# Expert layers of a mixture of experts: second-layer products of one expert issued in turn with first-layer products of the next, one activation buffer, weights refilled by quarters

## Chip, core and metric

One core of a Trainium2 chip runs the whole program. The metric is the device time of one execution in microseconds (us). TensorE is "PE" in the profile (its weight loads "PEld"), VectorE "DVE", ScalarE "ACT", GpSimd "POOL", SyncE "SP"; SP issues most of the transfers.

## What is computed

A graph attention layer over 2048 nodes of 512 features, added to its input, and then a mixture of 8 experts. The change touches only the experts, which in the reference are:

```python
expert_in = expert_in.at[expert_idx, pos_c].add(x_flat * keep[:, None])   # 8 experts, 256 slots each, 512 features
hidden = jax.nn.gelu(jnp.einsum('ecd,edf->ecf', expert_in, w1))           # first layer, 512 -> 2048
expert_out = jnp.einsum('ecf,efd->ecd', hidden, w2)                       # second layer, 2048 -> 512
y = expert_out[expert_idx, pos_c] * (gate * keep)[:, None]
```

The result is added to the output of the attention layer. Everything is float32.

## The kernel before

The attention part and the routing run first and end with a scatter of the 2048 rows into the slots of their experts in DRAM. Then the experts follow one after the other, in the function `expert(e, k, more)`, which exists once for each engine. Engines are synchronised by counting semaphores only; the order of work on each engine is the order in which the code is written.

Every float32 product is made of three products in the faster float32 format of TensorE (`F32R`): each operand is split into a high part (a copy in that format, made by ACT) and a low part (raw minus high, made by DVE), and high·high, high·low and low·high are summed in PSUM (`product`, L928 to L931).

For one expert (E = 8 experts, C = 256 slots, FT = 16 tiles of 128 hidden features, GP = 8 pairs of them, called groups here):

- **First layer.** 16 tiles x 4 chunks of the 512 inputs x 3 parts = 192 matmuls of 256 columns: `w1` is the stationary operand, the transposed slots `xT_hi`/`xT_lo` stream. One group (two tiles, 24 matmuls) fills one of the PSUM banks 0 to 3. After a group PE counts up `h_product`; ACT applies gelu twice (L577, into `h_raw` and `h_hi`), DVE subtracts (L891, `h_lo`, in the same memory as `h_raw`) and counts up `h_ready`.
- **Second layer.** 16 tiles x 2 halves of the slots x 3 parts = 96 matmuls of 512 columns: `h` is stationary, `w2` streams. They accumulate in PSUM banks 4 and 5 over the whole layer. At the end DVE evacuates each bank (L904: times the gate, plus the residual, into `y`), counts up `y_ready`, and POOL scatters `y` to the output (L463).
- **Turning the next expert's slots.** Between the two layers PE transposes the next expert's normalised slots (`turn_slots`, L925, 8 transposes), ACT and DVE split them into `xT_hi`/`xT_lo`, which have two buffers.
- **Weights.** 8 MB for each expert, in 1 MB pieces `w1_0` to `w1_3` and `w2_0` to `w2_3`, one buffer each (raw and low part share memory). SP refills a piece of `w1` when the groups that use it are through, and one of `w2` when `w2_used` says so. ACT splits a `w2` piece after every other group of the same expert's first layer, and the four `w1` pieces of the next expert in one row after the last group; DVE follows (L878).

The line that makes PE wait for the evacuated banks stands ahead of the first product of the second layer (L1071); between it and the end of the previous second layer lies the whole first layer of an expert:

```python
for c in range(CT):
    if f == 0:
        wait(pe, y_ready, (e - 1) * CT + c + 1)
```

Of the kernel before, what the change touches and what calls it, by code (L numbers as in the profile page):

```python
# [46 lines left out]
P = 128  # L47
# [55 lines left out]
def gnn_moe(nc, x, adj, W_seq, a1, a2, W_out, b_out, router_w, w1, w2, out):  # L103
# [10 lines left out]
    WC = 4  # L114
# [8 lines left out]
    NT, NM = 11, 8  # L123
    assert len(ACT_TILES) % NT == 0 and T % NM == 0
# [4 lines left out]
    with ExitStack() as ctx:  # L129
# [129 lines left out]
        slot_rows = [after("slot_rows0", [P, ROW], F32)]  # L259
        slot_rows += [after(f"slot_rows{k}", [P, ROW], F32) for k in range(1, 2 * CT)]  # L260
        slot_xn = [after(f"slot_xn{k}", [P, D], F32) for k in range(CT)]
        y = [after(f"y{k}", [P, D], F32) for k in range(CT)]
        assert cursor[0] <= W_BASE, (cursor[0], W_BASE)

# [39 lines left out]
        w_hi_ready, w_ready, w2_used = sem("w_hi_ready"), sem("w_ready"), sem("w2_used")  # L304
        xT_hi_ready, h_hi_ready = sem("xT_hi_ready"), sem("h_hi_ready")
        slot_in = [sem(f"slot_in{k}") for k in range(2)]
# [23 lines left out]
        assert GROUPS[0].stop <= ROUTE_0 - 6  # L330

# [4 lines left out]
        def _(sp):  # L336
# [57 lines left out]
            def load_slots(e, k):  # L394
                for c in range(CT):
                    wait(sp, y_out[c], 16 * (e - 1))
                for c in range(CT):
                    sp.dma_start(slot_rows[CT * k + c][:], slots_dram[bass.ds(e * C + c * P, P), :]).then_inc(slot_in[k], 16)
            sp.wait_ge(scattered, 16 * T)
            load_slots(0, 0)  # L400
            load_slots(1, 1)

            def refill(e, k, more=True):
                for c in range(WC):
                    sp.wait_ge(h_product, (e - 1) * GP + (c + 1) * (GP // WC))
                    load_w1(e, c)
                for c in range(WC):
                    if c < WC - 1:
                        sp.wait_ge(w2_used, (e - 1) * (WC - 1) + c + 1)
                    else:  # L410
                        sp.wait_ge(y_product, e * CT)
                    load_w2(e, c)
                if more:
                    load_slots(e + 1, 1 - k)
            refill(1, 1)
            with sp.Fori(1, E // 2 - 1) as i:
                refill(i * 2, 0)
                refill(i * 2 + 1, 1)
            refill(E - 2, 0)
            refill(E - 1, 1, more=False)  # L420
# [4 lines left out]
        def _(pool):  # L425
# [33 lines left out]
            for e in range(E):  # L459
                for c in range(CT):  # L460
                    n = e * CT + c
                    pool.wait_ge(y_ready, n + 1)
                    pool.indirect_dma_start(out, bass.IndirectOffsetOnAxis(slot_rows[n % (2 * CT)][:].bitcast(U32)[:, D + 1:D + 2], 0),  # L463
                                            y[c][:], None, bounds_check=N - 1, oob_is_err=False).then_inc(y_out[c], 16)
# [5 lines left out]
        def _(act):  # L470
# [91 lines left out]
            def turn_slots(e, k):  # L562
                for c in range(CT):
                    act.wait_ge(sx_turned, e * CT + c + 1)
                    act.activation(xT_hi[k][:, :, c * P:(c + 1) * P],
                                   ps[:, 6 + c, :].rearrange("p (a b) -> p a b", b=P), ACT.Copy).then_inc(xT_hi_ready, 1)

            def first_part(hi, raw, loaded, e):
                act.wait_ge(loaded, e * 16 + 16)
                act.activation(hi[:], raw[:], ACT.Copy).then_inc(w_hi_ready, 1)  # L570

            def expert(e, k, more):
                for g in range(GP):

                    act.wait_ge(h_product, e * GP + g + 1)
                    for dst in (h_raw, h_hi):
                        ins = act.activation(dst[:, 2 * g:2 * g + 2, :].rearrange("p a b -> p (a b)"), ps[:, g % 4, :], ACT.Gelu_apprx_tanh)  # L577
                    ins.then_inc(h_hi_ready, 1)
                    if g % 2 == 0:
                        first_part(w2_hi[g // 2], w2_raw[g // 2], w2_in[g // 2], e)  # L580
                if more:
                    turn_slots(e + 1, 1 - k)
                    for c in range(WC):
                        first_part(w1_hi[c], w1_raw[c], w1_in[c], e + 1)
            for c in range(WC):
                first_part(w1_hi[c], w1_raw[c], w1_in[c], 0)
            turn_slots(0, 0)
            expert(0, 0, True)
            expert(1, 1, True)
            with act.Fori(1, E // 2 - 1) as i:  # L590
                expert(i * 2, 0, True)
                expert(i * 2 + 1, 1, True)
            expert(E - 2, 0, True)
            expert(E - 1, 1, False)
# [3 lines left out]
        def _(dve):  # L598
# [270 lines left out]
            def norm_slots(e, k):  # L869
                dve.wait_ge(slot_in[k], (e // 2 + 1) * 16 * CT if isinstance(e, int) else (e - k) * 8 * CT + 16 * CT)  # L870
                for c in range(CT):
                    wait(dve, sx_turned, (e - 1) * CT + c + 1)
                    r = slot_rows[CT * k + c]
                    dve.tensor_scalar(slot_xn[c][:], r[:, 0:D], r[:, D + 2:D + 3], r[:, D + 3:D + 4], ALU.subtract, ALU.mult).then_inc(sx_ready, 1)

            def second_part(lo, raw, hi, count):
                dve.wait_ge(w_hi_ready, count)
                dve.tensor_tensor(lo[:], raw[:], hi[:].bitcast(F32), ALU.subtract).then_inc(w_ready, 1)  # L878

            def turn_slots(e, k):  # L880
                for c in range(CT):
                    s = slice(c * P, (c + 1) * P)
                    dve.wait_ge(xT_hi_ready, e * CT + c + 1)
                    dve.tensor_tensor(xT_lo[k][:, :, s], ps[:, 6 + c, :].rearrange("p (a b) -> p a b", b=P),  # L884
                                      xT_hi[k][:, :, s].bitcast(F32), ALU.subtract).then_inc(xT_ready, 1)

            def expert(e, k, more):
                for g in range(GP):
                    pair = slice(2 * g, 2 * g + 2)
                    dve.wait_ge(h_hi_ready, e * GP + g + 1)  # L890
                    dve.tensor_tensor(h_lo[:, pair, :], h_raw[:, pair, :], h_hi[:, pair, :].bitcast(F32), ALU.subtract).then_inc(h_ready, 1)  # L891
                    if g % 2 == 0:
                        second_part(w2_lo[g // 2], w2_raw[g // 2], w2_hi[g // 2], e * 2 * WC + WC + g // 2 + 1)
                    if g == 3 and more:
                        norm_slots(e + 1, 1 - k)
                if more:
                    turn_slots(e + 1, 1 - k)
                    for c in range(WC):
                        second_part(w1_lo[c], w1_raw[c], w1_hi[c], (e + 1) * 2 * WC + c + 1)
                for c in range(CT):  # L900
                    dve.wait_ge(y_product, e * CT + c + 1)
                    wait(dve, y_out[c], e * 16)
                    r = slot_rows[CT * k + c]
                    dve.scalar_tensor_tensor(out=y[c][:], in0=ps[:, 4 + c, :], scalar=r[:, D:D + 1], in1=r[:, 0:D],  # L904
                                             op0=ALU.mult, op1=ALU.add).then_inc(y_ready, 1)
            for c in range(WC):
                second_part(w1_lo[c], w1_raw[c], w1_hi[c], c + 1)
            norm_slots(0, 0)
            turn_slots(0, 0)
            expert(0, 0, True)  # L910
            expert(1, 1, True)
            with dve.Fori(1, E // 2 - 1) as i:
                expert(i * 2, 0, True)
                expert(i * 2 + 1, 1, True)
            expert(E - 2, 0, True)
            expert(E - 1, 1, False)
# [3 lines left out]
        def _(pe):  # L920
# [127 lines left out]
            def expert(e, k, more):  # L1048
                pe.wait_ge(xT_ready, e * CT + CT)
                for g in range(GP):  # L1050
                    c = g * WC // GP
                    if g % (GP // WC) == 0:
                        pe.wait_ge(w_ready, e * 2 * WC + c + 1)
                    wait(pe, h_ready, e * GP + g - 3)
                    for f in range(2 * g, 2 * g + 2):
                        cols = slice((f - c * FC) * P, (f - c * FC + 1) * P)
                        for d in range(DK):
                            ins = product(ps[:, g % 4, (f % 2) * C:(f % 2 + 1) * C], w1_hi[c][:, d, cols], w1_lo[c][:, d, cols],
                                          xT_hi[k][:, d, :], xT_lo[k][:, d, :], f % 2 == 0 and d == 0, d == DK - 1)
                    ins.then_inc(h_product, 1)  # L1060
                if more:
                    turn_slots(e + 1)
                for f in range(FT):
                    w = f // FC
                    if f % FC == 0:
                        pe.wait_ge(w_ready, e * 2 * WC + WC + w + 1)
                    if f % 2 == 0:
                        pe.wait_ge(h_ready, e * GP + f // 2 + 1)
                    for c in range(CT):
                        if f == 0:  # L1070
                            wait(pe, y_ready, (e - 1) * CT + c + 1)  # L1071
# [38 lines left out]
```

## Time and profile before

| | us |
|---|---|
| median of 3 runs | 1049.76 (1049.07 to 1051.13) |
| span of the profiled execution | 1049.9 |
| from the first matmul of expert 0 to the evacuation of the last output | 671.4 to 1042.4 |
| PE busy | 931.5 (89%) |
| DVE busy | 741.6 (71%) |
| ACT busy | 668.2 (64%) |

The profiled execution has no time of its own other than its span; that and the median of the three runs are 0.1 us apart. Busy shares are means over the span: in the graph attention part DVE and PE share the limit, in the expert part the shares of DVE and ACT are lower than the table's. A matmul's listed duration is longer than its slot, since matmuls overlap in the array: what one costs is read from start to start.

### The profile page before, as it was taken

How to read it: one execution, taken by the hardware profiler on the slowest of the kernel's cores; microseconds unless marked ns; L12 is line 12 of the kernel's file. 1: busy time of each engine (PE TensorE's matmuls, PEld its weight loads, DVE VectorE, ACT ScalarE, POOL GpSimd, SP SyncE). 2: the span in 40 equal slices, each digit the busy share in tenths (PEclk: the TensorE clock that was granted, in tenths of full speed). 3: DMA queues.
4: the chain of work that ended last, by engine and by line, in shares of the span. 5: the costliest groups of instructions: out<-in, count | busy, mean ns of one | idle time of the engine just before them, and what ended most of it. 6: DMA issues, size and time to landing. Idle time of an engine off the chain costs nothing.

```text
span 1049.9 us, 28209 instructions
## 1 busy us (share of the span) xinstructions
PE 931.5 (89%) x11695; PEld 858.1 (82%) x11695; DVE 741.6 (71%) x1058; ACT 668.2 (64%) x611; POOL 45.4 (4%) x55
## 2 busy tenths in 40 slices
PE   1998598989898989897989982499999999999997
PEld 1997598989898989897965652499898989989895
DVE  6996699797979797978748886273655647364550
ACT  4695799797979797979624554273554737364460
POOL 3000000000000000000000005100000000000000
PEclk9899699999999989998989995699999999999999
DMA  6686211111111111112036116355575756556510
GB/s 252 245 297 210 86 43 44 42 44 42 44 43 43 43 43 43 43 43 93 2 133 269 51 60 232 106 183 196 205 239 165 239 178 219 200 200 221 179 61 13
DMA packets 54206, 133.70 MB, mean 127 GB/s; under 512 B 3890, under 2 KB 3890, under 8 KB 49984
## 3 DMA queue, kind: packets, MB, share of 16 engines
q1 hardware_dynamic: 51536, 124.25, 34.0%
q0 software_dynamic: 2560, 7.75, 1.9%
q8 instruction: 97, 1.59, 0.6%
q14 instruction: 13, 0.11, 0.0%
HBM read 115.69 MB, written 16.97 MB: 126 GB/s over the span
## 4 chain that ended last, share of the span: by engine, by line
PE 87%; DVE 5%; issue 2%; DMA 2%; POOL 1%; ACT 1%; SPq 0%; DVEq 0%; POOLq 0%; ACTq 0%
PE ps L930 40%; PE ps L990 23%; PE ps L994 13%; PE ps L1009 5%; PE ps L925 3%; POOL slots_dram L455 1%; PE ps L945 1%; PE ps L1015 1%; DVE above L745 1%; DVE mask L761 1%; ACT both L512 1%; DVE w_times_a L322 1%; DMA router_sb<-in_L_ffn_router_w_dram 1%; DVE w_score L632 1%; DMA a_row<-s1T_dram 0%
## 5 line engine op out<-in xcount | busy, mean ns | idle before, releaser
L990 PE MATMUL ps<-tables,mask 128*128 128x132 f16 x4096 | 387.0, 224 | 41.0 <-DVE mask L761 38.8
L990 PEld LDWEIGHTS ps<-tables,mask 128*128 128x128 fp8e4 x4096 | 382.1, 101 | 43.5 <-issue 43.5
L994 PE MATMUL ps<-tables,adjT 128*128 128x66 f16 x4096 | 386.6, 199 | 0.0
L994 PEld LDWEIGHTS ps<-tables,adjT 128*128 128x128 fp8e4 x4096 | 379.2, 99 | 0.0
L521 ACT ACTIVATE relu<-a_row,steep_now 128x2048 fp8e4<-128x2048 f32 x176 | 334.9, 1990 | 5.7 <-DMA a_row<-s1T_dram 4.8
L878 DVE TENSOR_TENSOR w_lo<-w_raw,w_hi 128x2048 fp32r<-128x2048 f32 x64 | 144.4, 2287 | 36.9 <-ACT w_hi L570 36.9
L930 PE MATMUL ps<-xT_hi,w_hi 128*128 128x256 f32 x512 | 145.9, 285 | 1.4 <-DVE xT_lo L884 1.4
L930 PE MATMUL ps<-xT_hi,w_lo 128*128 128x256 f32 x512 | 146.2, 286 | 0.0
L930 PE MATMUL ps<-xT_lo,w_hi 128*128 128x256 f32 x512 | 145.4, 284 | 0.0
L577 ACT ACTIVATE h_raw<-ps 128x512 f32<-128x512 f32 x64 | 38.3, 598 | 165.1 <-PE ps L930 165.1
L761 DVE TENSOR_TENSOR mask<-relu,adjT 128x512 int32<-128x512 int32 x176 | 119.0, 683 | 7.0 <-ACT relu L521 4.1
L570 ACT ACTIVATE w_hi<-w_raw 128x2048 fp32r<-128x2048 f32 x64 | 120.1, 1925 | 0.0
L745 DVE TENSOR_SCALAR above<-a_row,neg_b 128x2048 uint8<-128x2048 f32 x80 | 102.3, 1278 | 0.0
L930 PE MATMUL ps<-w_hi,h_hi 128*128 128x512 f32 x256 | 101.6, 397 | 0.0
L930 PE MATMUL ps<-w_hi,h_lo 128*128 128x512 f32 x256 | 101.1, 395 | 0.0
L930 PE MATMUL ps<-w_lo,h_hi 128*128 128x512 f32 x256 | 101.0, 395 | 0.0
L930 PEld LDWEIGHTS ps<-xT_hi,w_hi 128*128 128x128 f32 x512 | 97.9, 191 | 2.1 <-DVE xT_lo L884 1.8
L930 PEld LDWEIGHTS ps<-xT_lo,w_hi 128*128 128x128 f32 x512 | 97.8, 191 | 0.3
L930 PEld LDWEIGHTS ps<-xT_hi,w_lo 128*128 128x128 f32 x512 | 97.5, 190 | 0.0
L891 DVE TENSOR_TENSOR h_lo<-h_raw,h_hi 128x512 fp32r<-128x512 f32 x64 | 44.0, 688 | 47.7 <-ACT h_hi L577 47.3
L904 DVE SCALAR_TENSOR_TENSOR y<-ps,slot_rows 128x512 f32<-128x512 f32 x16 | 11.4, 748 | 85.9 <-PE ps L930 85.9
L512 ACT ACTIVATE both<-ps 128x528 f32<-128x528 f32 x32 | 19.4, 609 | 67.7 <-PE ps L994 67.7
(155 smaller groups left out, 1172.4 us busy)
## 6 DMA issues: line engine op xcount, KB each, us to landing
w_raw<-in_L_ffn_w_dram SPq DMA_DIRECT2D x64, 1024.0 KB, 5.3
adj_in<-in_adj_dram SPq DMA_DIRECT2D x16, 1024.0 KB, 4.9
a_row<-s1T_dram SPq DMA_DIRECT2D x16, 1024.0 KB, 4.7
slots_dram<-slot_init SPq DMA_DIRECT2D x1, 4128.0 KB, 16.9
slot_rows<-slots_dram SPq DMA_DIRECT2D x16, 258.0 KB, 2.9
x_in<-in_x_dram SPq DMA_DIRECT2D x16, 256.0 KB, 4.9
rows<-in_x_dram SPq DMA_DIRECT2D x4, 1024.0 KB, 9.9
out_dram<-rows SPq DMA_DIRECT2D x16, 256.0 KB, 2.0
```

Of the source, the lines that this page charges most:

```text
L521: act.activation(relus[n % NT][:], a_row[k][:], ACT.Relu, scale=STEEP, bias=steep_now[:, k, j:j + 1], saturate=False).then_inc(relu_ready, 1)
L570: act.activation(hi[:], raw[:], ACT.Copy).then_inc(w_hi_ready, 1)
L577: ins = act.activation(dst[:, 2 * g:2 * g + 2, :].rearrange("p a b -> p (a b)"), ps[:, g % 4, :], ACT.Gelu_apprx_tanh)
L745: dve.tensor_scalar(above[d][:], a_row[k][:], neg_b[:, bass.ds(h, 1), j:j + 1].rearrange("p o q -> p (o q)"), EDGE, ALU.is_gt, ALU.mult).t ...
L761: dve.tensor_tensor(masks[j % NM][:].bitcast(I32), source[:].bitcast(I32), adjT[:, j, :].bitcast(I32), ALU.bitwise_and).then_inc(mask_read ...
L878: dve.tensor_tensor(lo[:], raw[:], hi[:].bitcast(F32), ALU.subtract).then_inc(w_ready, 1)
L891: dve.tensor_tensor(h_lo[:, pair, :], h_raw[:, pair, :], h_hi[:, pair, :].bitcast(F32), ALU.subtract).then_inc(h_ready, 1)
L925: ins = pe.transpose(ps[:, dst_bank, d * P:(d + 1) * P], src[:, d * P:(d + 1) * P], ident[:])
L930: ins = pe.matmul(dst, a, b, start=first and n == 0, stop=last and n == 2, skip_group_check=True)
L990: ins = pe.matmul(node_ps[:, n, 0:2 * VC], masks[j % NM][:, cols].bitcast(F8), tb[:, j, 0:2 * VC], start=(j == 0 and n % 2 == 0), stop=Fal ...
L994: ins = pe.matmul(node_ps[:, n, 0:2 * VC].rearrange("p (b c) -> p b c", b=2)[:, :, DC:VC], adjT[:, j, cols].bitcast(F8), tb[:, j, 2 * VC:3 ...
L1009: ins = pe.matmul(ps[:, 2 + k, :], headsT[k][:, d, :], wout_sb[:, d, :], start=(d == 0), stop=(d == DK - 1))
```

## The change

`expert` becomes `phase(e)`, for e = -1 to 7, without the rolled loop. Phase e holds the second layer of expert e and the first layer of expert e+1. On PE the two are issued in turn: one second-layer matmul, then two of the first layer, 12 and 24 in a group. In the first group of phases 0 to 6, 12 matmuls of the first layer go ahead. The hidden activations keep their one buffer: group g of the next expert overwrites the tiles that the second layer read in the same group. The next expert's slots (now e+2) are turned after group 4 of a phase, with three sets of slot rows instead of two, whose room comes from placing `y` over two tensors that are no longer in use. SP refills quarter c of both weights (`w2` of e+1, `w1` of e+2) once groups 2c and 2c+1 of phase e are through, and `splits(e, c)` tells ACT and DVE which quarters to split after each even group.

```diff
+        def splits(e, c):
+            if e < 0:
+                yield 2, 0, c
+            elif c < 2 and e > 0:
+                yield 2, e, c + 2
+            elif c >= 2 and e + 1 < E:
+                yield 2, e + 1, c - 2
+            to = e + 1 if c < 2 else e + 2
+            if 0 < to < E:
+                yield 1, to, c + 2 if c < 2 else c - 2
...
+            def refill(e):
+                if SETS <= e + 2 < E:
+                    load_slots(e + 2)
                 for c in range(WC):
...
+                    sp.wait_ge(h_product, (e + 1) * GP + (c + 1) * QP)
+                    if e >= 0:
+                        load_w2(e + 1, c)
+                    if e + 2 < E:
+                        load_w1(e + 2, c)
...
+            def phase(e):
                 for g in range(GP):
...
+                    if e + 1 < E:
+                        pair = slice(2 * g, 2 * g + 2)
+                        dve.wait_ge(h_hi_ready, (e + 1) * GP + g + 1)
+                        dve.tensor_tensor(h_lo[:, pair, :], h_raw[:, pair, :], h_hi[:, pair, :].bitcast(F32), ALU.subtract).then_inc(h_ready, 1)
+                    c = g // QP
+                    if g % QP == 0:
+                        for m, at_e, at_c in splits(e, c):
+                            (w1_second if m == 1 else w2_second)(at_e, at_c)
+                    if g == GP // 2 - 1 and e + 2 < E:
+                        norm_slots(e + 2)
+                    if g == GP // 2 and e + 2 < E:
+                        turn_slots(e + 2)
+                if e >= 0:
+                    for c in range(CT):
+                        dve.wait_ge(y_product, e * CT + c + 1)
+                        wait(dve, y_out[c], e * 16)
+                        r = slot_rows[CT * (e % SETS) + c]
+                        dve.scalar_tensor_tensor(out=y[c][:], in0=ps[:, 4 + c, :], scalar=r[:, D:D + 1], in1=r[:, 0:D],
+                                                 op0=ALU.mult, op1=ALU.add).then_inc(y_ready, 1)
...
+            def into_y(e, f, n):
+                c, part = n // 3, n % 3
+                if f == 0 and part == 0:
+                    wait(pe, y_ready, (e - 1) * CT + c + 1)
...
+            def phase(e):
+                first, second = e + 1 < E, e >= 0
+                if first:
+                    pe.wait_ge(xT_ready, (e + 2) * CT)
                 for g in range(GP):
...
+                    late = first and second and g == 0
+                    if late:
+                        for n in range(3 * DK):
+                            into_h(e + 1, 0, n)
+                    for n in range(6 * CT):
+                        if second:
+                            into_y(e, 2 * g + n // (3 * CT), n % (3 * CT))
+                        if first:
+                            for m in range(1 if late else 2):
+                                i = n + 3 * DK if late else 2 * n + m
+                                ins = into_h(e + 1, 2 * g + i // (3 * DK), i % (3 * DK))
+                    if first:
+                        ins.then_inc(h_product, 1)
+                    if g == GP // 2 and e + 2 < E:
+                        turn_slots(e + 2)
```

On PE, before, the end of the turning of the slots and the start of a second layer (experts 5 to 6; the number behind a tile's name is that of its buffer):

```order
L925 MATMUL ps<-ident_49,slot_xn0_202 128x128 [waits xT_ready,sx_ready]
...
L925 MATMUL ps<-ident_49,slot_xn1_203 128x128 [waits xT_ready,sx_ready]
...
L930 MATMUL ps<-w2_0_hi_169,h_hi_197 128x512 [waits y_ready,h_ready,w_ready]
...
L930 MATMUL ps<-w2_0_hi_169,h_hi_197 128x512 [waits y_ready]
...
L930 MATMUL ps<-w2_0_hi_169,h_hi_197 128x512 [waits h_ready]
```

On PE, now, the boundary between phase 0 and phase 1: the last two matmuls of phase 0, the twelve that go ahead (in part), and the start of the turn-taking:

```order
L1059 MATMUL ps<-xT_hi1_192,w1_3_lo_189 128x256
L1059 MATMUL ps<-xT_hi0_191,w1_0_hi_181 128x256 [waits w2_ready,h_ready,w1_ready,xT_ready]
...
L1059 MATMUL ps<-xT_hi0_191,w1_0_lo_180 128x256
L1067 MATMUL ps<-w2_0_hi_169,h_hi_197 128x512 [waits y_ready]
L1059 MATMUL ps<-xT_hi0_191,w1_0_hi_181 128x256
L1067 MATMUL ps<-w2_0_lo_168,h_hi_197 128x512
L1059 MATMUL ps<-xT_lo0_193,w1_0_hi_181 128x256
L1067 MATMUL ps<-w2_0_hi_169,h_lo_196 128x512
L1059 MATMUL ps<-xT_hi0_191,w1_0_lo_180 128x256
L1067 MATMUL ps<-w2_0_hi_169,h_hi_197 128x512 [waits y_ready]
```

The wait for `y_ready` used to stand a whole first layer behind the end of the previous second layer; it now stands twelve matmuls of 256 columns behind it.

On DVE, before, the end of an expert: the last hidden tiles, the next slots, the four quarters of the next `w1`, and the evacuation of the output:

```order
L891 TENSOR_TENSOR h_lo_196<-h_raw_195,h_hi_197 128x512 [waits h_hi_ready]
L884 TENSOR_TENSOR xT_lo1_194<-ps,xT_hi1_192 128x4x128 [waits xT_hi_ready] x2
L878 TENSOR_TENSOR w1_0_lo_180<-w1_0_raw_179,w1_0_hi_181 128x2048 [waits w_hi_ready]
L878 TENSOR_TENSOR w1_1_lo_183<-w1_1_raw_182,w1_1_hi_184 128x2048 [waits w_hi_ready]
L878 TENSOR_TENSOR w1_2_lo_186<-w1_2_raw_185,w1_2_hi_187 128x2048 [waits w_hi_ready]
L878 TENSOR_TENSOR w1_3_lo_189<-w1_3_raw_188,w1_3_hi_190 128x2048 [waits w_hi_ready]
L904 SCALAR_TENSOR_TENSOR y0_204<-ps,slot_rows0_198 128x512 [waits y_out0,y_product]
L904 SCALAR_TENSOR_TENSOR y1_205<-ps,slot_rows1_199 128x512 [waits y_out1,y_product]
```

On DVE, now, the end of a phase (from group 4 on):

```order
L903 TENSOR_TENSOR h_lo_196<-h_raw_195,h_hi_197 128x512 [waits h_hi_ready]
L889 TENSOR_TENSOR w2_0_lo_168<-w2_0_raw_167,w2_0_hi_169 128x2048 [waits w2_hi_ready]
L885 TENSOR_TENSOR w1_0_lo_180<-w1_0_raw_179,w1_0_hi_181 128x2048 [waits w1_hi_ready]
L895 TENSOR_TENSOR xT_lo1_194<-ps,xT_hi1_192 128x4x128 [waits xT_hi_ready] x2
L903 TENSOR_TENSOR h_lo_196<-h_raw_195,h_hi_197 128x512 [waits h_hi_ready] x2
L889 TENSOR_TENSOR w2_1_lo_171<-w2_1_raw_170,w2_1_hi_172 128x2048 [waits w2_hi_ready]
L885 TENSOR_TENSOR w1_1_lo_183<-w1_1_raw_182,w1_1_hi_184 128x2048 [waits w1_hi_ready]
L903 TENSOR_TENSOR h_lo_196<-h_raw_195,h_hi_197 128x512 [waits h_hi_ready]
L917 SCALAR_TENSOR_TENSOR y0_206<-ps,slot_rows4_202 128x512 [waits y_out0,y_product]
L917 SCALAR_TENSOR_TENSOR y1_207<-ps,slot_rows5_203 128x512 [waits y_out1,y_product]
```

The evacuation of the output now follows the low part of the phase's last hidden group, and two weight quarters stand one group ahead of that.

## Rows read from the trace of the kernel before

**Rows 1.** The page, busy time of each engine.

```profile
PE 931.5 (89%) x11695; PEld 858.1 (82%) x11695; DVE 741.6 (71%) x1058; ACT 668.2 (64%) x611; POOL 45.4 (4%) x55
```

**Rows 2.** Chain that ended last, by time: start us, us, what.

```profile
671.41 25.19 PE ps L930 x192
...
697.47 45.11 PE ps L930 x288
...
974.59 67.75 PE ps L930 x384
1042.36 0.76 DVE y L904
```

**Rows 3.** Experts' window: length, busy of PE, PEld, DVE, ACT, POOL, PEclk, DMA, GB/s.

```profile
671.41:1042.36 370.95, 370.91 (x2360) 336.63 (x2360) 201.86 (x167) 184.53 (x203) 13.62 (x14) 0.99 0.53 177
```

**Rows 4.** Timeline of PE: start us, us, engine line op; expert 0 and one full expert.

```profile
671.79 0.41 PE L930 MATMUL ps<-xT_lo,w_hi 128*128 128x256 f32 x1
672.00 0.41 PE L930 MATMUL ps<-xT_hi,w_lo 128*128 128x256 f32 x1
...
858.06 0.28 PE L930 MATMUL ps<-xT_hi,w_hi 128*128 128x256 f32 x1
...
881.10 1.04 PE L925 MATMUL ps<-ident,slot_xn 128*128 128x128 f32 x8
881.90 0.48 PE L930 MATMUL ps<-w_hi,h_hi 128*128 128x512 f32 x1
...
904.27 0.28 PE L930 MATMUL ps<-xT_hi,w_hi 128*128 128x256 f32 x1
```

**Rows 5.** Timeline, a group's last matmul and what ACT does after it.

```profile
878.10 0.28 PE L930 MATMUL ps<-xT_hi,w_lo 128*128 128x256 f32 x1
...
878.42 0.60 ACT L577 ACTIVATE h_raw<-ps 128x512 f32<-128x512 f32 x1 [1.79 <-PE ps L930]
879.39 1.92 ACT L570 ACTIVATE w_hi<-w_raw 128x2048 fp32r<-128x2048 f32 x1
```

**Rows 6.** Timeline of DVE: hidden tiles, a weight quarter, hidden tiles.

```profile
879.54 0.69 DVE L891 TENSOR_TENSOR h_lo<-h_raw,h_hi 128x512 fp32r<-128x512 f32 x1 [1.06 <-ACT h_hi L577]
881.35 2.29 DVE L878 TENSOR_TENSOR w_lo<-w_raw,w_hi 128x2048 fp32r<-128x2048 f32 x1 [1.11 <-ACT w_hi L570]
883.56 0.68 DVE L891 TENSOR_TENSOR h_lo<-h_raw,h_hi 128x512 fp32r<-128x512 f32 x1
```

**Rows 7.** Timeline of the end: last matmuls of bank 4, then evacuations.

```profile
1041.22 0.40 PE L930 MATMUL ps<-w_hi,h_lo 128*128 128x512 f32 x1
...
1041.66 1.45 DVE L904 SCALAR_TENSOR_TENSOR y<-ps,slot_rows 128x512 f32<-128x512 f32 x2 [18.77 <-PE ps L930]
```

**Rows 8.** Timeline in expert 0: PE late in group 4, DVE then.

```profile
687.77 0.28 PE L930 MATMUL ps<-xT_hi,w_lo 128*128 128x256 f32 x1
...
688.13 1.00 DVE L874 TENSOR_SCALAR slot_xn<-slot_rows 128x512 f32<-128x512 f32 x2
```

**Rows 9.** Timeline of PE in the attention heads: two gaps.

```profile
144.52 0.20 PE L994 MATMUL ps<-tables,adjT 128*128 128x66 f16 x1
146.20 0.22 PE L990 MATMUL ps<-tables,mask 128*128 128x132 f16 x1 [1.48 <-DVE both L722]
...
221.35 0.20 PE L994 MATMUL ps<-tables,adjT 128*128 128x66 f16 x1
224.74 0.22 PE L990 MATMUL ps<-tables,mask 128*128 128x132 f16 x1 [3.19 <-DVE mask L761]
```

**Rows 10.** PE by window behind the two gaps: us, busy, PEclk, DMA, GB/s.

```profile
146.20:149.60 3.40, 3.40 (x75) 1.00 0.03 10
...
225.70:229.11 3.41, 3.41 (x46) 0.50 0.00 0
```

**Rows 11.** Timeline of PE in a head; seven pairs of matmuls lie between.

```profile
149.82 0.22 PE L990 MATMUL ps<-tables,mask 128*128 128x132 f16 x1
...
150.46 0.22 PE L990 MATMUL ps<-tables,mask 128*128 128x132 f16 x1
```

**Rows 12.** DMA issues, 660 to 1050 us: KB each, median us to landing.

```profile
w_raw<-in_L_ffn_w_dram SPq DMA_DIRECT2D x56, 1024.0 KB, 5.2
```

More of the change, by code:

```diff
@@ L572, in expert @@
-            def expert(e, k, more):
-                for g in range(GP):
[L575 to L584, printed above, removed]
@@ L585, in _, with w1_first @@
-            for c in range(WC):
[L586 to L594, printed above, removed]
+            def w1_first(e, c):
+                act.wait_ge(w1_in[c], e * 16 + 16)
+                act.activation(w1_hi[c][:], w1_raw[c][:], ACT.Copy).then_inc(w1_hi_ready, 1)
@@ new lines, in w2_first @@
+            def w2_first(e, c):
+                act.wait_ge(w2_in[c], e * 16 + 16)
+                act.activation(w2_hi[c][:], w2_raw[c][:], ACT.Copy).then_inc(w2_hi_ready, 1)
+            def phase(e):
+                for g in range(GP):
+                    if e + 1 < E:
+                        act.wait_ge(h_product, (e + 1) * GP + g + 1)
+                        for dst in (h_raw, h_hi):
+                            ins = act.activation(dst[:, 2 * g:2 * g + 2, :].rearrange("p a b -> p (a b)"), ps[:, g % 4, :], ACT.Gelu_apprx_tanh)
+                        ins.then_inc(h_hi_ready, 1)
+                    c = g // QP
+                    if g % QP == 0:
+                        for m, at_e, at_c in splits(e, c):
+                            (w1_first if m == 1 else w2_first)(at_e, at_c)
+                    if g == GP // 2 and e + 2 < E:
+                        turn_slots(e + 2)
@@ L597, in _ @@
+            for c in range(WC):
+                w1_first(0, c)
+            turn_slots(0)
+            for e in range(-1, E):
+                phase(e)
         @block.vector
@@ L888, in expert @@
+            def phase(e):
                 for g in range(GP):
[L889 to L905, printed above, removed]
@@ L906, in _ @@
-            for c in range(WC):
[L907 to L916, printed above, removed]
+                    if e + 1 < E:
+                        pair = slice(2 * g, 2 * g + 2)
+                        dve.wait_ge(h_hi_ready, (e + 1) * GP + g + 1)
+                        dve.tensor_tensor(h_lo[:, pair, :], h_raw[:, pair, :], h_hi[:, pair, :].bitcast(F32), ALU.subtract).then_inc(h_ready, 1)
@@ L919, in _ @@
+            for c in range(WC):
+                w1_second(0, c)
+            norm_slots(0)
+            turn_slots(0)
+            for e in range(-1, E):
+                phase(e)
         @block.tensor
@@ L1046, in turn_slots @@
                     turn(6 + c, slot_xn[c], sx_turned)
-            def expert(e, k, more):
-                pe.wait_ge(xT_ready, e * CT + CT)
-                for g in range(GP):
[L1051 to L1071, printed above, removed]
-                        s = slice(c * P, (c + 1) * P)
-                        ins = product(ps[:, 4 + c, :], h_hi[:, f, s], h_lo[:, f, s], w2_hi[w][:, f % FC, :], w2_lo[w][:, f % FC, :],
-                                      f == 0, f == FT - 1)
-                        if f == FT - 1:
-                            ins.then_inc(y_product, 1)
-                    if f % FC == FC - 1 and f < FT - 1:
-                        ins.then_inc(w2_used, 1)
@@ new lines, in into_h @@
+            def into_h(e, f, n):
+                d, part = n // 3, n % 3
+                w, cols = f // FC, slice(f % FC * P, (f % FC + 1) * P)
+                return pe.matmul(ps[:, f // 2 % 4, (f % 2) * C:(f % 2 + 1) * C],
+                                 (w1_lo if part == 2 else w1_hi)[w][:, d, cols], (xT_lo if part == 1 else xT_hi)[e % 2][:, d, :],
+                                 start=(f % 2 == 0 and n == 0), stop=(n == 3 * DK - 1), skip_group_check=True)
+            def into_y(e, f, n):
+                c, part = n // 3, n % 3
+                if f == 0 and part == 0:
+                    wait(pe, y_ready, (e - 1) * CT + c + 1)
+                ins = pe.matmul(ps[:, 4 + c, :], (h_lo if part == 2 else h_hi)[:, f, c * P:(c + 1) * P],
+                                (w2_lo if part == 1 else w2_hi)[f // FC][:, f % FC, :],
+                                start=(f == 0 and part == 0), stop=(f == FT - 1 and part == 2), skip_group_check=True)
+                if f == FT - 1 and part == 2:
+                    ins.then_inc(y_product, 1)
@@ L1079, in _ @@
             pe.wait_ge(slots_ready, len(GROUPS))
             turn_slots(0)
-            expert(0, 0, True)
-            expert(1, 1, True)
-            with pe.Fori(1, E // 2 - 1) as i:
-                expert(i * 2, 0, True)
-                expert(i * 2 + 1, 1, True)
-            expert(E - 2, 0, True)
-            expert(E - 1, 1, False)
+            for e in range(-1, E):
+                phase(e)
 _INS = ["x", "adj", "L0_gnn_W_seq", "L0_gnn_a1", "L0_gnn_a2", "L0_gnn_W_out", "L0_gnn_b_out",
```

87 lines of the change are left out of this document (44 added, 43 removed).

## Prediction

> **What bounds the kernel now.** The page comes first: PE is busy for 89% of the span, more than any other engine [rows 1]. The change starts with the experts, so the chain that ended last is read from there: from 671.41 to 1042.36 us it holds nothing but PE, matmuls and eight short transposes between experts [rows 2]. The window over just that stretch confirms it: PE busy 370.91 of 370.95 us, ACT 184.53 and DVE 201.86, the transfers at 0.53 of their share, the clock at 0.99 [rows 3]. So TensorE is never kept waiting here. A new order of its matmuls cannot fill a hole; it can only change what a matmul costs, or make a hole.
>
> What a matmul costs is read from the starts. One expert has 192 matmuls of 256 columns from 858.06 to 881.10, 0.1200 us each, and 96 of 512 columns from 881.90 to 904.27, 0.2330 us each [rows 4]. At TensorE's full 2.4 GHz, one column a cycle would be 0.1067 and 0.2133, so the two kinds stand 13 and 20 ns above their columns. At the lower clock, at the start of expert 0, it is 0.21 us for 256 columns, which is one column a cycle of 1.2 GHz [rows 4].
>
> **The change part by part.**
>
> *Taking turns.* A group of a full phase holds 24 matmuls of 256 columns and 12 of 512: 24 x 0.1200 + 12 x 0.2330 = 5.68 us, and eight groups are 45.4 us, the same as the two layers one after the other. Whether a mixed row keeps these prices no row shows in this format. The nearest is the attention heads, where a matmul of 132 and one of 66 columns alternate: seven pairs from 149.82 to 150.46, 91 ns a pair [rows 11], against 82.5 ns for 198 columns at full clock; 9 ns a pair, for two switches. The bound above is that a mixed pair pays this 9 ns on top of its own excess: 12 pairs of switches a group, 56 groups, 6 us. The bound below is that all of the excess goes: 24 x 13 + 12 x 20 = 0.55 us a group, 31 us over 56. I take no change: the excess is there at both widths, in rows where every neighbour is alike, so nothing shows that it comes from the neighbour.
>
> The Trainium skill weighs against me here. "TensorE: Matmul & The Clock Gate", section "Wait — 56ns, not 53.3ns?", says that back-to-back matmuls are N / 2.4 GHz plus about 2.5 ns apart. That would be 0.109 and 0.216 us, 5.21 us a group. Rows 4 do not bear it out for this format in either layer; if the mixed order brought it about, the sum would come out 26 us lower.
>
> *The wait for the evacuated banks.* This is the main term. PE may not start the second layer of phase e before DVE has evacuated banks 4 and 5 of phase e-1. Before, a first layer of 23 us lay between [rows 4]. Now twelve matmuls do. Set 0 at the start of a phase's last matmul. Without a wait the first second-layer matmul would start at 0.12 + 12 x 0.12 = 1.56. DVE's side: gelu starts 0.32 behind the last matmul's start, the next ACT instruction 1.29, the low part of the hidden tiles (h_lo) 1.44 if DVE is free [rows 5, 6]. But DVE has the weight quarters of group 6 ahead of it. Group 6 ends at -5.68; ACT splits w2 from -4.39 to -2.47 and w1 to -0.55 (1.92 us each [rows 5]); DVE starts w2_lo 0.04 behind, at -2.43; its instructions follow one another 0.08 before the listed end (2.29 us long, 2.21 to the next [rows 6]), so w1_lo starts at -0.22 and h_lo at 1.99. The first evacuation follows 0.61 later, at 2.60; two take 1.45 us and each begins 0.04 behind its matmul's end when DVE is free [rows 7], so one is 0.75, ready at 3.35. PE resumes at 3.39. **Stall: 3.39 - 1.56 = 1.83 us**, at six boundaries (phases 0 to 5 into 1 to 6): 11.0 us. The second bank is ready at 4.05, PE comes to it at 3.39 + 3 x 0.353 = 4.45: no second stall. What is queued behind PE's wait is the whole rest of the phase; ACT and DVE simply get everything later, so nothing of this is won back.
>
> At the boundary of phases 6 and 7 there is no first layer to go ahead, but also no w1 quarter on DVE: h_lo at 1.44, first bank ready at 2.80, PE resumes at 2.84 instead of 0.12. **Stall: 2.72 us.** The boundary into phase 0 has no earlier output to wait for.
>
> *Turning the slots after group 4.* In the full phases DVE has 5.68 us between the end of group 3 and this place and needs under 4. In phase -1 a group lasts only half of that. There DVE normalises the slots from 688.13 on for 1.00 us, after the same instructions as before, while group 4 ends at 687.77 + 0.12 = 687.89 [rows 8]. The second four transposes start at 689.17 at the earliest and take half of the 0.80 that eight take to the next matmul [rows 4]: 689.57 instead of 688.69. **Stall: 0.9 us.** The seven turnings themselves only move.
>
> *Weights.* A 1 MB piece lands 5.2 us after its issue [rows 12]. Two are now issued together, some 10.4 us if the second waits for the first, and ACT takes them up three groups after they are freed, 17 us; PE needs them three groups later again. In phase -1 the groups last 2.9 us, but only w1 is refilled, every 5.8 us. In phase 7 the last quarter is freed at the end of phase 6, is split by some 10 us and is needed at 2.7 + 6 x 2.8 = 19.5. All hidden. If a quarter came late it would stop PE at an even group, and ACT ahead of its gelus with it. SP waits for a scatter of `y` ahead of its refills, but that scatter starts 4 us into the phase and the first refill is due at 11.4. ACT and DVE do the work of before, half of the time idle [rows 3].
>
> *The clock.* A gap of 1.68 us from start to start in the heads left the clock at full, one of 3.39 us was followed by 3.41 us at the low one [rows 9, 10]. The new gaps are 1.95 us (six) and 2.84 us (one). By the nearest row the six leave it alone and the last one does not. A stretch of 3.41 us at the low clock does 3.41 x 0.120 / 0.213 = 1.92 us of work, so it costs 1.5 us. Both ends stay open: none of the seven, 0; all, 10.5 us.
>
> **Sum:** 11.0 + 2.7 + 0.9 + 1.5 = 16.1 us. On the profiled execution's own 1049.9 us that is 1066.0; the median of the runs is 0.1 below it, so **1065.9 us**.
>
> **The rivals.**
>
> 1. *The matmuls get cheaper when mixed.* For it: both kinds have an excess that the columns do not explain, and the head's pair shows that a neighbour may matter. Against it: the excess is there in layers of either width. It is worth up to 31 us against 14.6 us of stalls, so from 47% of the excess on (0.26 us a group) the change is not slower. All of it: 1065.9 - 31 = 1035 us; two thirds: 1045. This is the side on which the change is faster. Chance 0.13.
> 2. *The clock falls after most of the short stalls as well.* The six gaps lie between the two rows, nearer to the one that did nothing. Six more times 1.5: 1075 us. Chance 0.2.
> 3. *A mixed row costs more,* by the head pair's 9 ns: 1072 us, or more if each switch costs that. Chance 0.09.
> 4. *The stalls are smaller,* because DVE or ACT get through sooner than my row by row sum (w1_lo would have to be done before the gelus, for example): 1.32 us a boundary without it, and no clock loss: 1061; with half of the stalls covered 1056. Chance 0.13.
> 5. The forecast: 0.45.
>
> **How the numbers follow.** The likeliest case by itself reaches from 1062 (no clock loss, slightly shorter waits) to 1069 (two clock losses more). For 8 in 10 the range must take in rivals 2 to 4 and leave out most of rival 1: 1050 to 1078. Of rival 1's 0.13 about 0.09 end below 1047.7 us, 0.2% under the time before (a measurement of this kernel can hardly tell less than that from no change); with a little for causes not seen, faster 0.11. Within 0.2%: 0.05, from rivals 1 and 4. Slower: 0.84.
>
> **What the new profile would show.** Right: PE matmuls waiting for DVE `y` at seven places, 1.8 us six times and 2.7 once, one short wait for `slot_xn` near 688, and starts within a group that average 5.68 us for 36 matmuls. The low clock once behind 1020 us and nowhere else. ACT and DVE busy times as before. Wrong: groups of 5.2 or of 5.8 us, a clock below 1.00 in several phases, waits for `w_lo`, or no wait for `y`. I would be most wrong through the price of a mixed row, as it is paid 56 times over.

## The result and the profile after

The changed kernel takes 1066.99 us in the median of 4 runs (1066.3 to 1067.72), the kernel before 1049.94 us beside it: ratio 1.0152, 95% interval 1.0138 to 1.0167, slower by 1.5%. The profiled execution spans 1065.9 us, 16.0 us more than the one before. The forecast was 1065.9 us in the median.

The page, busy time of each engine (against [rows 1]):

```profile
PE 932.9 (88%) x11695; PEld 858.4 (81%) x11695; DVE 741.5 (70%) x1058; ACT 668.7 (63%) x611; POOL 47.1 (4%) x55
```

The same window as in [rows 3], from the first matmul of the experts to the end of the last, in the order length, PE, PEld, DVE, ACT, POOL, clock, DMA, GB/s:

```profile
671.88:1058.27 386.39, 372.52 (x2360) 337.09 (x2360) 201.45 (x167) 184.93 (x203) 15.57 (x14) 0.99 0.48 169
```

The same 2360 matmuls take 386.4 us instead of 371.0: PE is idle for 13.9 of them, and busy for 1.6 us more (372.52 against 370.91). Who waited for whom on PE in this stretch (engine line, us in total, times, longest):

```profile
PE ps L1067 <- DVE y L917: 13.2, 7, 2.7
PE ps L1059 <- DVE xT_lo L895: 1.4, 1, 1.4
PE ps L933 <- DVE slot_xn L881: 0.7, 1, 0.7
```

Before, there was no such wait behind the first matmul. Seven times PE waits for an evacuated bank, once for a normalised slot; no weight quarter is late for it. (The 1.4 us stand ahead of the first matmul, as in the kernel before.)

One boundary (phase 1 into 2) in the timeline, DVE first, then ACT, then PE: start us, us, engine line op.

```profile
789.30 0.69 DVE L903 TENSOR_TENSOR h_lo<-h_raw,h_hi 128x512 fp32r<-128x512 f32 x1 [3.98 <-ACT h_hi L589]
791.11 2.29 DVE L889 TENSOR_TENSOR w_lo<-w_raw,w_hi 128x2048 fp32r<-128x2048 f32 x1 [1.11 <-ACT w_hi L582]
793.32 2.28 DVE L885 TENSOR_TENSOR w_lo<-w_raw,w_hi 128x2048 fp32r<-128x2048 f32 x1
795.52 0.68 DVE L903 TENSOR_TENSOR h_lo<-h_raw,h_hi 128x512 fp32r<-128x512 f32 x1
796.13 1.40 DVE L917 SCALAR_TENSOR_TENSOR y<-ps,slot_rows 128x512 f32<-128x512 f32 x2
```

```profile
793.78 0.60 ACT L589 ACTIVATE h_raw<-ps 128x512 f32<-128x512 f32 x1 [0.90 <-PE ps L1059]
794.28 0.59 ACT L589 ACTIVATE h_hi<-ps 128x512 fp32r<-128x512 f32 x1
```

```profile
793.47 0.28 PE L1059 MATMUL ps<-xT_hi,w_lo 128*128 128x256 f32 x1
...
794.88 0.28 PE L1059 MATMUL ps<-xT_hi,w_lo 128*128 128x256 f32 x1
796.92 0.50 PE L1067 MATMUL ps<-w_hi,h_hi 128*128 128x512 f32 x1 [1.76 <-DVE y L917]
```

ACT is through with the hidden tiles at 794.87, but DVE is in the w1 quarter until 795.6; the hidden tiles and the evacuation follow it without a pause. The twelve matmuls ahead end their issue at 795.0, and PE goes on at 796.92. The phase's last matmul, the first of the three PE lines, started 0.32 us ahead of the gelu, and PE goes on 3.46 us behind that start (3.457 to 3.460 at the six boundaries); the forecast had 3.39.

What a group of 36 matmuls costs in turn, from the start of the first matmul of group 6 of phase 2 to that of the first of phase 3, two groups or 72 matmuls later:

```profile
830.11 0.39 PE L1067 MATMUL ps<-w_hi,h_hi 128*128 128x512 f32 x1
...
841.30 0.27 PE L1059 MATMUL ps<-xT_hi,w_hi 128*128 128x256 f32 x1
```

That is 5.60 us a group (11.19 / 2), not the 5.68 that the prices of [rows 4] make.

PE in the first boundary's gap and right behind it, and behind the last one (window, busy, clock, DMA, GB/s):

```profile
745.62:748.21 2.59, 0.84 (x6) 1.00 0.91 315
748.21:751.63 3.42, 3.42 (x12) 0.50 1.01 390
1034.93:1038.35 3.42, 3.42 (x10) 0.50 0.28 107
```

The second and third line are stretches at the low clock; in the kernel before the granted clock is 1.00 from 676.3 to 1041.9 us. The one behind the first boundary holds 12 matmuls, a third of a group, which at full clock take 1.87 us: 1.55 us lost.

**Where the 16.0 us are,** from the starts of all 2360 matmuls: the eight gaps 15.15 us beyond the normal spacing (from start to start six of 2.03 to 2.04 us and one of 2.93 at the boundaries, one of 0.95 in phase -1); matmuls right behind a gap 0.76, since the first one is followed after 0.34 us and not after 0.23; two stretches at the low clock 3.11; cheaper matmuls, in all groups, -3.45; the stretch begins 0.47 later, in the part that the change leaves alone. Together 16.0.

### The profile page after: what moved, and what is told of

The parts are those of the page before. It is cut to its first block, busy times and chain, and to the rows that moved or that the text cites. A ratio compares the mean times of both kernels' runs of the same rounds, so it can differ in the third digit from the quotient of the medians.

```text
span 1065.9 us, 27914 instructions
## 1 busy us (share of the span) xinstructions
PE 932.9 (88%) x11695; PEld 858.4 (81%) x11695; DVE 741.5 (70%) x1058; ACT 668.7 (63%) x611; POOL 47.1 (4%) x55
## 4 chain that ended last, share of the span: by engine, by line
PE 79%; DVE 9%; ACT 5%; issue 3%; DMA 2%; POOL 1%; SPq 0%; DVEq 0%; POOLq 0%; ACTq 0%
PE ps L998 22%; PE ps L1067 15%; PE ps L1059 14%; PE ps L1002 12%; PE ps L1017 5%; PE ps L938 5%; PE ps L933 3%; ACT relu L529 2%; DVE w_lo L889 1%; POOL slots_dram L463 1%; ACT w_hi L582 1%; PE ps L953 1%; DVE w_lo L885 1%; PE ps L1023 1%; DVE above L752 1%
## 5 line engine op out<-in xcount | busy, mean ns | idle before, releaser
L1067 PEld LDWEIGHTS ps<-w_hi,h_hi 128*128 128x128 f32 x256 | 48.8, 191 | 17.5 <-DVE y L917 11.8
L582 ACT ACTIVATE w_hi<-w_raw 128x2048 fp32r<-128x2048 f32 x32 | 61.4, 1920 | 2.1 <-DMA w_raw<-in_L_ffn_w_dram 2.1
```

Source lines behind the costliest of these rows:

```text
L582: act.activation(w2_hi[c][:], w2_raw[c][:], ACT.Copy).then_inc(w2_hi_ready, 1)
L1067: ins = pe.matmul(ps[:, 4 + c, :], (h_lo if part == 2 else h_hi)[:, f, c * P:(c + 1) * P], (w2_lo if part == 1 else w2_hi)[f // FC][:, f % ...
```

## Experiments

Because the part ahead of the experts moves by some us from execution to execution with the same code (the first matmul of the experts starts between 667.9 and 673.2 us in these traces), the traces are compared by the stretch from the start of the first expert matmul to that of the last: 370.5 us before, 386.0 after. Ratios are to the kernel before on the same chip.

**w1_behind: one weight quarter out of the way.** On DVE in `phase`:

```diff
                         for m, at_e, at_c in splits(e, c):
+                            if m == 1 and c == WC - 1 and e >= 0:
+                                deferred = (at_e, at_c)
+                                continue
                             (w1_second if m == 1 else w2_second)(at_e, at_c)
...
+                if deferred:                 # behind the evacuation
+                    w1_second(*deferred)
```

> Of the changed kernel alone, on VectorE the low part of the w1 quarter that stands after group 6 moves behind the evacuation of the output. Theory (the stall is the queue on VectorE: quarter, hidden tiles, evacuation): the hidden tiles start 1.44 us behind the last matmul instead of about 2.0, the six gaps of PE at the phase boundaries shrink from 2.03 to about 1.5 us start to start, 3.3 us less in all, and 1.5 us more if the clock no longer falls at the first of them: 1062 to 1064 us. Rival (the gap is set by ScalarE's two gelus and the hand-overs, and the quarter only fills a wait): no change, 1067.

1056.94 us, ratio 1.0059 (1.0040 to 1.0078). Stretch 380.8 us, 5.2 less than after, where the theory had 3.3 to 4.8: 3.7 from the six gaps and 1.55 from the stretch at the low clock that is gone. The time fell by more than the theory's 1062 to 1064 us: against the ratios of the changed kernel (1.0152, and 1.0141 in after_again) it is 9 to 10 us less. In the traced execution, the slowest of the six, the experts also begin 2.2 us earlier, in code that the edit leaves alone; what else the untraced ones save stays open. The boundary on DVE and PE:

```profile
790.80 0.69 DVE L904 TENSOR_TENSOR h_lo<-h_raw,h_hi 128x512 fp32r<-128x512 f32 x1 [1.50 <-ACT h_hi L589]
791.41 1.40 DVE L921 SCALAR_TENSOR_TENSOR y<-ps,slot_rows 128x512 f32<-128x512 f32 x2
792.74 2.28 DVE L885 TENSOR_TENSOR w_lo<-w_raw,w_hi 128x2048 fp32r<-128x2048 f32 x1
```

```profile
790.79 0.28 PE L1065 MATMUL ps<-xT_hi,w_lo 128*128 128x256 f32 x1
792.21 0.50 PE L1073 MATMUL ps<-w_hi,h_hi 128*128 128x512 f32 x1 [1.14 <-DVE y L921]
```

DVE now waits for ACT, and the gap is 1.42 us from start to start instead of 2.03. All six are that short, and the clock stays up behind each.

**y_first: the evacuation ahead of the last hidden tiles.** As above, and on DVE the block of `y` moves ahead of the wait for `h_hi_ready`:

```diff
                 for g in range(GP):
+                    if e >= 0 and g == GP - 1:
+                        for c in range(CT):
+                            dve.wait_ge(y_product, e * CT + c + 1)
...                          # wait for y_out, scalar_tensor_tensor, y_ready as before
                     if e + 1 < E:
                         pair = slice(2 * g, 2 * g + 2)
```

> Of the changed kernel alone, on VectorE the evacuation of both output banks goes ahead of the low part of the phase's last hidden group, and the w1 quarter of group 6 goes behind it. Theory (all the loss is the late evacuation and the low clock that follows it): the first bank is free before PE's last matmul of the phase, the second 0.84 us behind it, so all seven gaps close, 14.3 us, and both stretches at the low clock in the experts, 3 us: 1049.5 to 1050.5 us, level with the kernel before. Rival (PE would wait there anyway, for the hidden tiles, weights or transfers): a gap of over 1 us stays at the boundaries, 1057 or more.

1047.98 us, ratio 0.9972 (0.9958 to 0.9986): faster than the kernel before by 0.3%, and 1.5 to 2.5 us below the theory. Stretch 368.8 us, 17.2 less than after, where the theory had 17.3. At the boundary of phases 1 and 2 the evacuation now starts before the phase's last matmul (788.79 us), and the hidden tiles follow it:

```profile
788.64 1.40 DVE L906 SCALAR_TENSOR_TENSOR y<-ps,slot_rows 128x512 f32<-128x512 f32 x2
790.23 0.69 DVE L911 TENSOR_TENSOR h_lo<-h_raw,h_hi 128x512 fp32r<-128x512 f32 x1 [0.18 <-ACT h_hi L589]
```

The six gaps are gone. The seventh, which the theory had closed as well, is 0.74 us instead of 2.93, and the 0.95 in phase -1, which the edit does not touch, stays:

```profile
PE ps L939 <- DVE slot_xn L881: 0.7, 1, 0.7
PE ps L1073 <- DVE y L906: 0.5, 1, 0.5
```

So the loss was the late evacuation and the low clock that followed it. The rival (PE would wait there anyway) falls.

**none_ahead: no cover.** On PE, `late = False`.

> Of the changed kernel alone, no first-layer matmuls go ahead in the first group of a phase: the turn-taking starts at once. Theory (the twelve matmuls are the cover of the wait): six gaps grow from 2.03 to about 3.45 us start to start, 8.6 us; as the gaps of that length in the attention heads were followed by 3.41 us at the low clock, five more such stretches of 1.5 us: about 1083 us. If gaps of that length do not bring the clock down here: 1075.5. Rival (the wait is not for the evacuation): no change, 1067.

1081.08 us, ratio 1.0283 (1.0259 to 1.0308); stretch 402.2 us. The six gaps are 3.55 us, and PE's wait for `y` grows by 9.1 us:

```profile
PE ps L1067 <- DVE y L917: 22.3, 7, 3.3
```

The clock fell behind five of the six and behind the last one, and these six stretches cost 10.3 us.

**ahead24: 24 matmuls ahead instead of 12,** through the whole phase, with the waits for the PSUM bank and the weights moved one group ahead. The very last first-layer matmul stays at the end of the phase:

```diff
-                    late = first and second and g == 0
-                    if late:
-                        for n in range(3 * DK):
-                            into_h(e + 1, 0, n)
+                    if first and second and g == 0:
+                        for i in range(AHEAD):
+                            into_h(e + 1, i // (3 * DK), i % (3 * DK))
...
+                                i = 6 * DK * g + 2 * n + m + (AHEAD if second else 0)
+                                if i < 3 * DK * FT - 1:
+                                    ins = into_h(e + 1, i // (3 * DK), i % (3 * DK))
```

> Of the changed kernel alone, the first layer runs 24 matmuls ahead of the second instead of 12, all through a phase. Plain cover theory (what goes ahead hides the wait): six gaps shrink by 1.44 us to 0.6, no low clock at the first: about 1057 us. Queue theory (what counts is the work that ScalarE and VectorE have between the end of group 6 and the evacuation): the last group now holds only 12 second-layer matmuls, 2.9 us instead of 5.7, so both weight quarters run into it; hidden tiles on VectorE start 4.7 us behind the last matmul, the bank is free at 6.1, PE wanted it at 3.0: gaps of about 3.2 us, longer than before, most of them followed by a low clock: about 1080 us.

1081.34 us, ratio 1.0291 (1.0268 to 1.0315); stretch 399.7 us. This tells the two ideas of cover apart: with twice the matmuls ahead the six gaps grow from 2.03 to 3.27 us, as the queue theory had it (about 3.2). The boundary on DVE, then on PE:

```profile
794.24 2.29 DVE L890 TENSOR_TENSOR w_lo<-w_raw,w_hi 128x2048 fp32r<-128x2048 f32 x1 [1.11 <-ACT w_hi L583]
796.45 2.28 DVE L886 TENSOR_TENSOR w_lo<-w_raw,w_hi 128x2048 fp32r<-128x2048 f32 x1
798.65 0.68 DVE L904 TENSOR_TENSOR h_lo<-h_raw,h_hi 128x512 fp32r<-128x512 f32 x1
799.25 1.40 DVE L918 SCALAR_TENSOR_TENSOR y<-ps,slot_rows 128x512 f32<-128x512 f32 x2
```

```profile
796.78 0.28 PE L1060 MATMUL ps<-xT_hi,w_lo 128*128 128x256 f32 x1
800.05 0.51 PE L1068 MATMUL ps<-w_hi,h_hi 128*128 128x512 f32 x1 [3.00 <-DVE y L918]
```

What went ahead at the start is missing at the end: the last group has 12 matmuls, 2.9 us, and both weight quarters run into it.

**blocks: inside a group first the 12, then the 24.**

```diff
-                    for n in range(6 * CT):
...
+                    for n in range(6 * CT if second else 0):
+                        into_y(e, 2 * g + n // (3 * CT), n % (3 * CT))
+                    for i in range(3 * DK if late else 0, 6 * DK if first else 0):
+                        ins = into_h(e + 1, 2 * g + i // (3 * DK), i % (3 * DK))
```

> Of the changed kernel alone, inside each group the 12 second-layer matmuls are issued in a row and then the first-layer ones, instead of in turn. Theory A (taking turns makes a group cheaper, 5.62 us instead of 12 x 0.2330 + 24 x 0.1200 = 5.68): 0.06 us more in each of 56 groups, 3.3 us: about 1070 us. Theory B (the price of a matmul does not depend on its neighbours, and the 5.62 have another cause): 1067, with 5.62 us a group in its trace.

1064.75 us, ratio 1.0129 (1.0108 to 1.0150). That is below both forecasts, 1070 and 1067. Its stretch is 386.2 us, 0.2 more than after's, with one stretch at the low clock less (1.55 us) and 0.3 us less in the six gaps: the matmuls themselves cost some 2 us more, 5.65 us a group. That lies between theory A's 5.68 and theory B's 5.62, and the times alone do not tell it from after. So the same order was tried on top of y_first, where no gap at the six boundaries and no low clock behind one stand in the way:

**y_first_blocks: the same on top of y_first.**

> y_first, with the 12 second-layer matmuls of a group in a row and then the 24 of the first layer. No gaps and no low clock in either, so the price of the order alone. Theory (mixed rows are cheaper by 0.04 us a group, the difference between 5.65 in blocks and 5.61 in turn): 2.2 us more than y_first, about 1050.2 us. Rival (the order changes nothing): 1048.0.

1049.15 us, ratio 0.9991 (0.9979 to 1.0004), beside 0.9972 for y_first; the intervals overlap. The stretches are 370.4 and 368.8 us, 1.6 apart. By the starts, a matmul of 512 columns takes 232.9 ns in blocks and 231.7 in turn, one of 256 columns 118.9 and 118.1, so a group 5.65 and 5.61: taking turns is cheaper by 0.03 us a group, 1.8 in all, where 2.2 were expected. The measured times point the same way but do not prove it.

**after_again: the changed kernel once more,** on the chip that also ran ahead24, y_first_blocks and the runs below.

> The changed kernel unaltered, for comparison on this chip. Every theory expects 1065 to 1068 us, a ratio near 1.015, gaps of 2.03 us at six boundaries and 2.93 at the last.

1065.72 us, ratio 1.0141 (1.0119 to 1.0164), stretch 386.3 us, the same gaps, and the same two stretches at the low clock.

**best: the two gaps that y_first left.** In phase -1 the three engines turn the next slots after group 5, and in phase 7 both tiles of a pair go to bank 4 before bank 5:

```diff
-                    if g == GP // 2 and e + 2 < E:
+                    if g == GP // 2 + (e < 0) and e + 2 < E:
                         turn_slots(e + 2)
...
+                        if second and not first:
+                            into_y(e, 2 * g + n // 3 % 2, n // 6 * 3 + n % 3)
```

> The kernel with the evacuation moved ahead (y_first), with two more edits: in the first phase the next slots are turned after group 5 instead of 4, and in the last phase each pair of hidden tiles finishes its products into bank 4 before those into bank 5. Theory (two gaps of PE are left, 0.8 us for the normalised slots and 0.5 to 0.6 us for bank 5): both close, 1.4 us less than y_first, about 1046.6 us, ratio near 0.996. Rival (the second turning makes the transposed slots late for the next phase): a new gap near 698 us takes it back, 1048.

1047.41 us, ratio 0.9964 (0.9949 to 0.9978), stretch 368.1 us. Half of the theory holds: the gap in phase -1 closed, the last one stayed at 0.74 us. The reason given for it in the expectation, bank 5, was wrong, as the next run shows. In y_first's timeline the w2 quarter of group 6 is still ahead of the first evacuation:

```profile
1014.08 2.29 DVE L889 TENSOR_TENSOR w_lo<-w_raw,w_hi 128x2048 fp32r<-128x2048 f32 x1 [1.11 <-ACT w_hi L582]
1016.29 1.40 DVE L906 SCALAR_TENSOR_TENSOR y<-ps,slot_rows 128x512 f32<-128x512 f32 x2
```

```profile
1016.44 0.28 PE L1065 MATMUL ps<-xT_hi,w_lo 128*128 128x256 f32 x1
1017.18 0.47 PE L1073 MATMUL ps<-w_hi,h_hi 128*128 128x512 f32 x1 [0.46 <-DVE y L906]
```

**best2: that quarter moved as well** (`if c == WC - 1 and e >= 0:` in place of `m == 1 and ...`, both quarters done last).

> The kernel best, with the w2 quarter of group 6 also moved behind the evacuation and the last hidden tiles on VectorE. In best the last gap stayed at 0.74 us start to start, because that quarter (2.29 us) still stood ahead of the first evacuation, not because of bank 5. Theory: the gap closes, 0.6 us less, no gap of PE over 0.4 us between the first and the last matmul of the experts; first to last matmul 367.5 us where best had 368.1; about 1046.8 us. Rival (moving the quarter makes the next phase wait for w2): a new wait for w_lo at group 2 of a phase, 1048 or more.

1047.72 us, ratio 0.9966 (0.9955 to 0.9978). PE waits for nothing between its first and last expert matmul, and the stretch is 367.5 us, as expected to a tenth, 3.0 less than before. These 3.0 us are cheaper matmuls, since there was no wait to remove. In time, where 1046.8 was expected, it is level with best and y_first: 0.3 to 0.4% faster than the kernel before, the most that was found.

**before_unrolled: is it the loop?** The kernel before, with `for i in range(1, E // 2 - 1)` in place of `Fori` on four engines.

> The kernel before, with the rolled loop over experts 2 to 5 written out on all four engines and nothing else: the change did this too. In the trace of before a 256-column matmul takes 118.7 ns in experts 0 and 1 and 120.0 ns in experts 2 to 7, the first that the loop reaches and those behind it; at the early price a group is 5.65 us, as in blocks. Theory (rolling the loop brings the dearer mode): 118.7 ns in all experts, 1152 x 1.3 ns = 1.5 us less, 1048.8 us beside 1050.5, so a part of the cheaper matmuls after the change comes from the written-out loop. Rival (it is not the loop): 120.0 ns from expert 2 on, no change.

1050.61 us, ratio 1.0002 (0.9989 to 1.0014). The theory fell: with the loop written out the 256-column matmuls take 118.7 ns in expert 0 and 120.0 ns from expert 1 on. Of the 3.45 us by which after's matmuls are cheaper, about 1.8 go to taking turns (y_first_blocks, by the starts); the rest is mostly the difference between long rows of 192 at 120.0 ns and rows of 24 at 118.9 in blocks, whose cause stays open.

## Why the prediction was right

**The bound.** PE had no hole in the experts, so a new order could only change what matmuls cost or make holes. It did both: 15.15 us of gaps against 3.45 us of cheaper matmuls.

**The stall at the boundaries.** The forecast was 1.83 us at six boundaries; measured are gaps of 2.03 to 2.04 less one spacing, 1.92. At the last it was 2.72, measured 2.81; in phase -1 0.9, measured 0.83. The cause was right, and the parts nearly so: w1_behind took out 0.61 us where the sum had 0.55, and with ahead24 the same way of reckoning gave about 3.2 us where 3.27 came. (Rival 4's 1.32 us without the w1 quarter should read 1.28 by the prediction's own sum; w1_behind measured 1.30.) Most of the missing 0.09 is probably the shorter group: ACT and DVE take up the quarters at the end of group 6, and the phase's last matmul comes 0.07 us sooner behind it (5.61 instead of 5.68). No run separates that.

**The clock.** The size was missed: one stretch was forecast, two came, 3.1 us instead of 1.5. "By the nearest row the six leave it alone" did not hold for one of the six. All gaps at the boundaries and in phase -1 in the traces of the changed kernel and of its variants, from start to start, one row for each length:

| gap, us | followed by the low clock |
|---|---|
| 0.72 to 0.96 | 0 of 11 |
| 1.42 | 0 of 6 |
| 1.94 to 2.04 | 2 of 18 |
| 2.93 | 5 of 5 |
| 3.26 to 3.28 | 4 of 6 |
| 3.55 | 5 of 6 |
| 4.02 | 1 of 1 |

Length alone does not decide it: the clock fell behind 2 of 18 gaps of about 2 us and behind 14 of 17 of 2.93 to 3.55. The rows are not independent draws: both falls at 2.0 us are the first boundary, once in each of the two traces of the same kernel, and the 2.93 us are always the last boundary. Two rows, [rows 9], were too few to place seven gaps by.

**The mixed row.** The step "I take no change" was off by 3.5 us: some 5.61 instead of 5.68 us a group. That is rival 1 in direction and 11% of its 31 us, and only about 1.8 us of it comes from mixing; it needed 47% to turn the sign. The head's pair in another format [rows 11], the upper bound, pointed the wrong way. The rule of the Trainium skill, "TensorE: Matmul & The Clock Gate", section "Wait — 56ns, not 53.3ns?", N / 2.4 GHz plus about 2.5 ns between back-to-back matmuls, would make 5.21 us a group, an estimate; by the starts it is 5.61 in turn and 5.65 in blocks, so the rule does not hold for this format in either order.

**What was left out.** The matmul right behind a gap costs 0.1 us more, 0.8 in all, and the experts of the traced execution begin half a microsecond later, which the change does not cause.

**Weights.** Hidden as forecast: PE waits for no weight in any trace. From 660 us on the median to landing is 5.4 us, against 5.2 [rows 12]:

```profile
w_raw<-in_L_ffn_w_dram SPq DMA_DIRECT2D x56, 1024.0 KB, 5.4
```

Of two quarters issued together the first lands after 5.2 to 5.7 us and the second after 7.3 to 8.7, less than the 10.4 that the prediction allowed for.

**The total.** That it came so close is partly luck, since the misses cancel: the matmuls were 3.5 us too dear, and clock, gaps, restarts and start together some 3.4 us too small. So the spans differ by 16.0 us where the sum had 16.1. The median is 1.1 us off by another step, the 0.1 us taken off to get from a span to a median: in every execution that has both, the time is 1.7 to 1.9 us above the span (1067.72 and 1065.9 us in the one profiled here), so a span compares well only with a span.

## What to carry over

When the limiting engine has no idle time, interleaving two of its stages removes nothing. It brings the end of an accumulation next to its next start, so look first at who has to empty the banks and what stands ahead of that on its queue. Here the whole loss hung on the place of one evacuation and one weight quarter on VectorE; with both moved, the small gain of the cheaper matmuls came through. Cover bought by running ahead at the start of a stage was taken from its end here: count what the other engines have to do in the last group before adding more.

## What the hardware showed that was not expected

- In this float32 format the start to start of a 256-column matmul comes in fixed patterns, 115-118-122-120-119 ns (mean 118.7) and 117-120-123 (mean 120.0), and a row of 192 keeps one of them. What selects it was not found; the rolled loop is not it.
- By the starts, taking turns with matmuls of 512 columns is cheaper than blocks of one kind, by 0.03 us in 5.65 for 36 matmuls; part of it may hang on the patterns above.
- A gap of 2.0 us on PE was followed by the low clock in 2 of 18 cases; one of 3.3 us left the clock at full in 2 of 6. The first matmul behind a gap was followed after 0.34 us instead of 0.23.
